# x1 turned by VectorE in 32 by 32 blocks instead of by TensorE

### Which function is being tuned?

```python
def attn(x):
    qkv = x @ Wqkv_w.T + Wqkv_b            # split in q, k, v, 16 heads
    scores = q @ (k * scale).T             # per head
    y = (scores * causal) @ v
    return y @ out_w.T + out_b

def ffn(x):
    h = silu(x @ wg.T) * (x @ wu.T)
    return h @ wd.T

x = layernorm(x + attn(x))                 # this is x1
x = layernorm(x + ffn(x))
```

### What does the change do?

VectorE turns x1 itself, with one instruction on a chunk that transposes each 32 by 32 block in place of its row and column of blocks, from SBUF to SBUF. TensorE has no x1 transposes left. The blocks are brought to their partitions by the transfers: the store writes the turned chunk to a scratch, and four loads for a tile, one for each group of 32 partitions, put the blocks together, in pieces of 256 elements. In x1's tile a row of 128 tokens of one feature group is now four runs of 32, and the order of the features within the contraction changes, so the host packs the gate and up weights to match. k is still transposed on TensorE.

```diff
-    x1f_scr = nc.dram_tensor("x1f_scr", [CHUNKS, P, D], BF16, kind="Internal").ap()
+    x1y_scr = nc.dram_tensor("x1y_scr", [CHUNKS * 4, 32, 4, 256], BF16, kind="Internal").ap()
...
-    x1_fm = put("x1_fm", [P, 2, 4, DC, P], BF16, base)
+    x1_fm = put("x1_fm", [P, 2, 16, DC, 32], BF16, base)
...
             def k_transposes(G):
...
-                if G > 2:
-                    e.wait_ge(sem["x1ev"], G - 2)
+                if G > 0:
+                    e.wait_ge(sem["ktev"], G)
...
-            def x1_transposes(G):
-                e.wait_ge(sem["ln"], G + 1)
-                e.wait_ge(sem["ktev"], min(G + 3, CHUNKS))
-                if G > 0:
-                    e.wait_ge(sem["x1ev"], G)
-                for fc in range(DC):
-                    ins = e.transpose(tr[:, fc * P:(fc + 1) * P], x1_tm[:, G % 2, fc * P:(fc + 1) * P], ident[:])
-                ins.then_inc(sem["x1T"], 1)
...
                 fill(G, 4)
-                if G > 0:
-                    x1_transposes(G - 1)
                 fill(G, 5)
...
-            def x1_evacuation(G):
-                e.wait_ge(sem["x1T"], G + 1)
+            def turn_x1(G):
+
+                e.wait_ge(sem["ln"], G + 1)
                 if G > 1:
                     e.wait_ge(sem["fm%d" % (G % 2)], 16 * (G // 2))
-                e.tensor_copy(x1f[:, G % 2, :], tr).then_inc(sem["x1ev"], 1)
+                e.transpose(x1y[:, G % 2, :], x1_tm[:, G % 2, :]).then_inc(sem["x1y"], 1)
...
-            def store_x1f(G):
-                e.wait_ge(sem["x1ev"], G + 1)
-                e.dma_start(out=x1f_scr[G], in_=x1f[:, G % 2, :]).then_inc(sem["fm%d" % (G % 2)], 16)
+            def store_x1y(G):
+                e.wait_ge(sem["x1y"], G + 1)
+                e.dma_start(out=x1y_scr[4 * G:4 * G + 4].rearrange("i b j n -> (i b) (j n)"),
+                            in_=x1y[:, G % 2, :]).then_inc(sem["fm%d" % (G % 2)], 16)
...
-                e.dma_start(out=x1_fm[:, f % 2, :, :, :].rearrange("p s k t -> p s (k t)"),
-                            in_=x1f_scr[4 * f:4 * f + 4].rearrange("s p n -> p s n"),
-                            ).then_inc(sem["lf%d" % (f % 2)], 16)
+                for j in range(4):
+                    e.dma_start(out=x1_fm[32 * j:32 * j + 32, f % 2, :, :, :].rearrange("p c k a -> p c (k a)"),
+                                in_=x1y_scr[16 * f:16 * f + 16, :, j, :].rearrange("c b n -> b c n"),
+                                ).then_inc(sem["lf%d" % (f % 2)], 16)
...
-    wgu = np.ascontiguousarray(gu.reshape(2, 6, 512, DC, P).transpose(1, 4, 0, 3, 2)).reshape(6, P, 8192)
+    wgu = np.ascontiguousarray(gu.reshape(2, 6, 512, 4, DC, 32).transpose(1, 3, 5, 0, 4, 2)).reshape(6, P, 8192)
```

More of the change, by code:

```diff
@@ L39 @@
     "proj", "kev", "qev", "vev", "kscale", "sc", "mask", "y", "yev", "S", "Sev", "kT", "ktev",
-    "op", "xob", "res", "sq", "mean", "var", "sqrt", "rstd", "ln", "x1T", "x1ev",
+    "op", "xob", "res", "sq", "mean", "var", "sqrt", "rstd", "ln", "x1y",
     "g", "u", "silu", "h", "dn", "last",
@@ L122, in build_core_program @@
     y_fm, _ = at("y_fm", [P, DC, P], BF16)
-    x1f, _ = at("x1f", [P, 2, D], BF16)
+    x1y, _ = at("x1y", [P, 2, D], BF16)
     S_sb, _ = at("S_sb", [P, 512], BF16)
@@ L209, in gate @@
                 if hc == 0:
-                    e.wait_ge(sem["lf%d" % (f % 2)], 16 * (f // 2 + 1))
+                    e.wait_ge(sem["lf%d" % (f % 2)], 64 * (f // 2 + 1))
                 if f == 0 and hc % 4 == 0:
@@ L342, in down @@
                 else:
-                    e.wait_ge(sem["x1ev"], CHUNKS)
+                    e.wait_ge(sem["ktev"], CHUNKS)
                     e.wait_ge(sem["Sev"], s_evacs(CHUNKS - 1))
@@ L395, in _ @@
                 up(0, hc)
-                if hc == 13:
-                    x1_transposes(CHUNKS - 1)
             for f in range(TILES):
@@ L546, in _ @@
                 if G > 0:
-                    x1_evacuation(G - 1)
+                    turn_x1(G - 1)
                 fill(G, 5)
@@ L553, in _ @@
                     if f == 0 and hc == 13:
-                        x1_evacuation(CHUNKS - 1)
+                        turn_x1(CHUNKS - 1)
                     if f > 0 and hc == 1:
@@ L716, in _ @@
                     e.wait_ge(sem["tm%d" % (G % 2)], 16 * (G // 2))
-                    e.wait_ge(sem["x1T"], G - 1)
+                    e.wait_ge(sem["x1y"], G - 1)
                 normalise(G, x1_tm[:, G % 2, :])
@@ L792, in _ @@
                 if G > 0:
-                    store_x1f(G - 1)
+                    store_x1y(G - 1)
             e.wait_ge(sem["op"], CHUNKS)
@@ L802, in _ @@
                 load_x1(0, cc)
-            store_x1f(CHUNKS - 1)
+            store_x1y(CHUNKS - 1)
             e.wait_ge(sem["fm0"], 16 * CHUNKS // 2)
```

### What does the profiler show before the change?

How to read it: one execution, slowest core, us unless ns; L and a number is a source line. 1 busy time by engine, 2 the same in 40 slices (tenths; PEclk the granted TensorE clock), 3 DMA queues, 4 the chain that set the end, 5 groups by cost and what they waited for, 6 DMA issues and landing times.

```text
span 1579.2 us, 23482 instructions; the slowest of 8 cores (1574.3 to 1579.2 us)
## 1 busy us (share of the span) xinstructions
PE 1551.3 (98%) x9154; PEld 727.2 (46%) x9154; DVE 429.5 (27%) x806; ACT 376.8 (24%) x583; POOL 176.5 (11%) x162
## 2 busy tenths in 40 slices
PE   6899999999999999999999999999999999999998
PEld 2345555545554554444444444444444444444443
DVE  0334444343443432121112112111212112111212
ACT  1122332323233243122112112113112112112111
POOL 3122322321221120010000000000000000001001
PEclk9999999999999999999999999999999999999999
DMA  9968766754321372511011011011002002002001
GB/s 139 173 136 161 148 132 136 155 123 96 95 67 55 94 253 83 192 67 40 1 64 44 1 61 47 1 41 67 1 29 79 0 21 87 1 8 73 0 1 54
DMA packets 39339, 119.49 MB, mean 76 GB/s; under 512 B 3904, under 2 KB 3904, under 8 KB 38208
## 3 DMA queue, kind: packets, MB, share of 16 engines
q1 hardware_dynamic: 28992, 81.55, 15.4%
q0 software_dynamic: 10096, 36.18, 14.4%
q10 hardware_dynamic: 144, 0.26, 0.0%
HBM read 120.59 MB, written 48.23 MB: 107 GB/s over the span
## 4 chain that ended last, share of the span: by engine, by line
PE 96%; DMA 2%; POOL 1%; another core or an unknown queue 0%; issue 0%; DVE 0%; POOLq 0%; ACT 0%; DVEq 0%; ACTq 0%
PE ps L224 21%; PE ps L238 21%; PE ps L359 20%; PE ps L179 13%; PE ps L190 7%; PE ps L310 7%; DMA wv_bf<-wv 2%; PE ps L260 1%; PE ps L274 1%; PE ps L281 1%; PE ps L321 1%; PE ps L330 1%; PE ps L299 1%; PE ps L348 1%; POOL x_fm L674 0%
## 5 line engine op out<-in xcount | busy, mean ns | idle before, releaser
L224 PE MATMUL ps<-x_fm,wgu 128*128 128x512 bf16 x1536 | 362.9, 379 | 0.0
L238 PE MATMUL ps<-x_fm,wgu 128*128 128x512 bf16 x1536 | 362.9, 379 | 0.0
L359 PE MATMUL ps<-wd_bf,h_fm 128*128 128x512 bf16 x1488 | 322.5, 379 | 0.0
L422 DVE TENSOR_TENSOR h_fm<-silu_s,ps 128x512 bf16<-128x512 bf16 x192 | 132.1, 688 | 502.0 <-PE ps L238 466.4
L224 PEld LDWEIGHTS ps<-x_fm,wgu 128*128 128x128 bf16 x1536 | 149.8, 98 | 180.2
L238 PEld LDWEIGHTS ps<-x_fm,wgu 128*128 128x128 bf16 x1536 | 149.7, 98 | 178.9
L578 ACT ACTIVATE silu_s<-ps 128x512 bf16<-128x512 f32 x192 | 114.8, 598 | 478.8 <-PE ps L224 478.6
L359 PEld LDWEIGHTS ps<-wd_bf,h_fm 128*128 128x128 bf16 x1488 | 145.6, 98 | 175.6
L591 ACT ACTIVATE sqs<-h1f 128x1024 bf16<-128x1024 f32 x63 | 66.5, 1055 | 366.4 <-DVE h1f L458 288.5
L670 POOL TENSOR_SCALAR h1f<-h1f,stats 128x1024 f32<-128x1024 f32 x31 | 37.0, 1194 | 908.0 <-DVE stats L511 908.0
L190 PE MATMUL ps<-wv_bf,x_fm 128*128 128x512 bf16 x512 | 120.5, 379 | 2.2 <-DMA wv_bf<-wv 2.2
(11 more groups left out here) (73 smaller groups left out, 692.6 us busy)
## 6 DMA issues: line engine op xcount, KB each, us to landing
xr<-x SPq DMA_DIRECT2D x32, 512.0 KB, 4.0
out<-h1f SPq DMA_DIRECT2D x31, 512.0 KB, 2.6
x1t_scr<-x_tm SPq DMA_DIRECT2D x32, 256.0 KB, 2.3
x1f_scr<-x1f SPq DMA_DIRECT2D x32, 256.0 KB, 3.7
wgu_scr<-wgu POOLq DMA_DIRECT2D x16, 512.0 KB, 8.8
x_fm<-x1f_scr SPq DMA_DIRECT2D x8, 1024.0 KB, 6.0
wgu<-wgu_scr SPq DMA_DIRECT2D x4, 2048.0 KB, 14.2
x_in<-x1t_scr SPq DMA_DIRECT2D x32, 256.0 KB, 2.6
```

The costliest lines, as they stand in the source:

```text
L224: ins = e.matmul(ps[:, b, :], pairs[hc // 4][:, 0, kc, (hc % 4) * P:(hc % 4 + 1) * P], x1_fm[:, f % 2, :, kc, :], start=(kc == 0), stop=(k ...
L238: ins = e.matmul(ps[:, b, :], pairs[hc // 4][:, 1, kc, (hc % 4) * P:(hc % 4 + 1) * P], x1_fm[:, f % 2, :, kc, :], start=(kc == 0), stop=(k ...
L359: ins = e.matmul(ps[:, b + n2, :], h_fm[:, hc, cc * P:(cc + 1) * P], wd[:, hc, n2 * 512:(n2 + 1) * 512], start=(hc == 0), stop=(hc == H3C ...
L422: e.tensor_tensor(h_fm[:, hc, :], silu_s[:, n % 2, :], ps[:, gu_bank(f, hc) + 1, :], ALU.mult).then_inc(sem["h"], 1)
```

### How fast was the old version?

| | |
|---|---|
| time, median of 3 runs | 1580.68 us (1580.41 to 1609.21) |
| the profiled execution's own time | 1580.78 us |
| its span on the slowest core | 1579.2 us |
| granted TensorE clock, eight cores | 0.996 to 0.998 |
| PE busy | 1551.3 us (98%) |
| DVE busy | 429.5 us (27%) |
| chain that ended last | PE 96%, DMA 2%, POOL 1% |
| PE's waits for data | 14.6 us wqa, 3.8 us wo, 2.2 us wv, all at first use |
| first and last start of an x1 transpose | 102.4 us, 625.4 us |

### What happened to the run time?

Change in run time: -0.84%.

The changed kernel takes 1567.21 us (median) where the kernel before, timed beside it, takes 1580.55 us: a ratio of 0.9916 with a 95% interval of 0.9894 to 0.9939, or 13.3 us less. Both medians hold one slow execution (1703.49 us and 1609.21 us), which the ratio leaves out; without these two the medians are 1566.80 us and 1580.41 us, 13.6 us apart. The profiled execution took 1565.84 us, its span is 1564.3 us.

What follows compares the result with a forecast made beforehand. The prediction took TensorE to bound the kernel almost throughout, so removing the x1 transposes would take about 14 us off the end: 1580.7 - 14 = about 1566 us, with a range of 1559 to 1577 us.

Steps and rivals of the forecast that it cites:

- The size of a slot: TensorE's 256 x1 transposes: listed 19.5 us, less 0.17 us of overlapping tail for each of 32 groups, saves about 14 us.
- VectorE's longer instruction: On VectorE, 32 copies of 691 ns become block transposes of about 1.2 us each, some 16 us more in total.
- None of that reaches the end: VectorE, busy 95.57 of 220 us in attention, loses its wait for TensorE; its extra time adds nothing at the end.
- The loads: Loads of x1: one 6.0 us transfer becomes four of smaller pieces; even three times the time fits before use.
- The way it might have ended slower: Gate/up matmuls on 32-element runs, a tenth slower: 65 us more, about 1632 us; chance of over 2% slower 0.06.

### Why was the prediction right?

The forecast was 1566 us, by taking the x1 transposes off a TensorE that is never idle; the kernel took 1567.21 us against 1580.55 us, 0.9916 of it (0.9894 to 0.9939). The main cause is TensorE's own time: 32 groups of eight transposes, each 0.45 us between two fills, or 14.4 us. The gain is that less about 0.8 us which come back as a wait for VectorE, 13.6 us, against 13.3 us between the medians. Three numbers show the cause. A chunk of attention takes 16.74 us where it took 17.19. With the transposes left out of the old kernel and nothing put in their place the time was 1565.73 us. With idle transposes put back into the changed kernel, tied to no data of x1, it was 1580.76 us, the old time.

**The size of a slot.** The prediction did not take the listed 19.5 us of busy time at its word; it took off 0.17 us for each group, the tail that overlaps the next group, and came to 14 us. That was right. The chain of waits has 0.45 us for a group, 56 ns a matmul, and TensorE's busy time as a whole fell by 14.4 us, since the overlapped part remains under the neighbours. The Trainium skill's page "TensorE: Matmul & The Clock Gate" gives, in the section "Back-to-back issue gap", N/2.4 + 2.5 ns as the gap of an isolated matmul at full clock, about 56 ns for 128 columns; the chain agrees with it. The same section's 81 ns or so for a sustained stream of weight loads and matmuls does not hold here, where every one of the 256 transposes had its weight load.

**VectorE's longer instruction.** About 1.2 us was assumed for the block transpose and 16 us more busy time; measured were 1.245 us, 17.7 us more for this instruction (39.8 us for 22.1 us) and 14.8 us more for VectorE as a whole. The Trainium skill's page "VectorE: DVE Perf Modes", section "The three transpose paths", has 311 ns for one 128 by 128 tile of bf16; this instruction turns eight such tiles' worth at 156 ns each, so here the trace decides.

**"None of that reaches the end."** This step, that VectorE's longer instruction costs nothing at the end, was slightly wrong. An up matmul in the last chunk of attention now waits 0.6 us for VectorE, on all eight cores, and the stretch from the first to the last gate matmul gives back 0.8 of the 2.3 us that its five groups of transposes were worth. The longer instruction is only a part of that: with idle transposes put back ahead of that matmul and the block transpose kept, it waited 0.1 us, and the stretch was 977.1 us against the old kernel's 976.9. The rest is the gain's own doing, since TensorE now comes to the matmul 0.45 us sooner. The prediction argued from VectorE's busy share, 95.57 of 220 us, and the share doesn't tell how close an instruction stands to its consumer: the turn comes behind the moments, which wait for ScalarE, and ahead of an evacuation that a matmul needs soon. With the block transpose made twice the kernel took 1573.54 us beside 1581.98 us of the old one, about 4 us of the gain were lost, and that wait was 1.9 us.

**The loads.** Four loads in pieces of 256 elements were to fit into the time between issue and use, and no matmul waited for them. From issue to landing they took 6.1 us in the median, where the one load took 6.0 us. The loads of tile 1, issued behind three transfers of 2 MB, took up to 24.3 us, more than the three times that were allowed for, but the one load took 24.6 us at that place in the old kernel too. They held up the issuing queue (below), and nothing of it reached TensorE.

**The way it might have ended slower.** Had reading x1 in runs of 32 elements slowed the gate and up matmuls by a tenth, the time would have been 1632 us. It did not: 187 of them in 40 us before and after, 214 ns each, and 362.9 us of busy time for the gate line both times.

### What carries over to other kernels?

Where one engine is busy without a gap, moving an operation off it pays what the operation takes in the chain of waits, not its listed busy time: eight transposes were listed with 0.61 us and were worth 0.45 us here. The engine that takes the work over needs room at the place where the work lands; look at which of its instructions stand behind it and how soon they are needed, not at its busy share. The engine that is relieved also comes sooner to what it needs from the other, by what it saved. The first chunk to lose its margin here was the last of the stage, which has no steps of a next chunk in between; that this is the reason was not tested.

### What did the hardware show unexpectedly?

Four loads in small pieces, issued behind large transfers, held up the queue that issues them, where one load of the same bytes did not. The SyncE queue while the loads of x1 for tile 1 are issued behind three loads of 2 MB (start us, us in issue), in the kernel before and in the changed one:

```profile
554.54 1.34 SPq L762 DMA_DIRECT2D wgu<-wgu_scr  x3
556.07 1.45 SPq L749 DMA_DIRECT2D x_fm<-x1f_scr  x1
566.13 0.33 SPq L732 DMA_DIRECT2D xr<-x  x1
```

```profile
541.71 1.33 SPq L752 DMA_DIRECT2D wgu<-wgu_scr  x3
543.24 15.21 SPq L739 DMA_DIRECT2D x_fm<-x1y_scr  x4
558.55 7.35 SPq L720 DMA_DIRECT2D xr<-x  x1
566.02 0.36 SPq L724 DMA_DIRECT2D x1t_scr<-x_tm  x1
```

The four issues took 15.21 us in place of 1.45 us, and the load of x behind them, 0.33 us otherwise, took 7.35 us. When the queue stood free, four such issues took 2.02 us. The two other kernels with the four loads show the same (15.07 and 15.48 us), and the one with the transposes left out and one load does not (1.53 us). Whether it is the pieces of 256 elements or the number of loads was not separated. GpSimd's bias addition, which waits for that load, then ended at 576.07 us, and the residual that reads it began at 584.90 us: 8.8 us of margin were left.
